# A third buffer for the expert blocks' gate and up weights, and another order of the loads

**Profile.** How to read it: one execution, slowest core, us unless ns; L and a number is a source line. 1 busy time by engine, 2 the same in 40 slices (tenths; PEclk the granted TensorE clock), 3 DMA queues, 4 the chain that set the end, 5 groups by cost and what they waited for, 6 DMA issues and landing times.

```text
span 2767.8 us, 40890 instructions
## 1 busy us (share of the span) xinstructions
PE 2461.5 (89%) x13984; PEld 2055.9 (74%) x13984; DVE 1506.8 (54%) x3071; ACT 1054.1 (38%) x2637; POOL 757.6 (27%) x689
## 2 busy tenths in 40 slices
PE   4799999998999969979899999978999999988886
PEld 2677777777877758858689889836777777777665
DVE  4777777776321132353455555655777777762112
ACT  2344444443211115534455555414444444431111
POOL 5443333332200022223211111004444444312002
PEclk7899999998999978979899999978999999989998
DMA  6422222011368830002111101001000000107775
GB/s 185 116 72 72 72 72 72 27 36 33 106 215 286 271 121 1 1 23 76 35 32 35 40 27 40 19 0 36 27 27 27 27 27 27 36 1 251 283 283 198
DMA packets 121212, 230.46 MB, mean 83 GB/s; under 512 B 11019, under 2 KB 62347, under 8 KB 120232
## 3 DMA queue, kind: packets, MB, share of 16 engines
q1 hardware_dynamic: 110084, 193.89, 21.6%
q0 software_dynamic: 11040, 35.40, 4.0%
HBM read 199.37 MB, written 47.19 MB: 89 GB/s over the span
## 4 chain that ended last, share of the span: by engine, by line
PE 59%; DVE 16%; issue 8%; DMA 7%; ACT 4%; POOL 3%; SPq 1%; DVEq 0%; ACTq 0%; POOLq 0%
PE bank L673 30%; PE bank L816 6%; PE bank L947 5%; DVE turned L1564 4%; DMA blk_gu<-in_L_gu 3%; PE bank L804 3%; PE bank L714 2%; PE bank L960 2%; DMA blk_gu<-gu_flat 2%; DVE nmax L1599 2%; DVE qb L1564 2%; DVE x L1542 2%; PE bank L688 1%; ACT sq L1176 1%; DVE ctx_lo L1619 1%
## 5 line engine op out<-in xcount | busy, mean ns | idle before, releaser
L1234 ACT ACTIVATE probs<-bank,nmax 112x375 f32<-112x375 f32 x384 | 220.3, 574 | 550.4 <-DVE nmax L1599 550.4
L816 PEld LDWEIGHTS bank<-probs_t,kv_r 125*128 125x128 f32 x2304 | 309.2, 192 | 59.2 <-issue 51.0
L1987 POOL TENSOR_TENSOR qb<-qb,turned 128x448 f32<-128x448 f32 x192 | 224.1, 1182 | 400.2 <-DVE turned L1564 400.2
L1599 DVE TENSOR_REDUCE nmax<-bank 112x1 f32<-112x375 f32 x384 | 208.3, 543 | 207.0 <-PE bank L673 203.8
L816 PE MATMUL bank<-probs_t,kv_r 125*128 125x112 f32 x2304 | 316.8, 274 | 0.5 <-DVE ctx_lo L1619 0.5
L947 PE MATMUL bank<-xt_blk,blk_gu 128*128 128x128 f32 (+1 forms) x1936 | 232.5, 280 | 51.9 <-DMA blk_gu<-in_L_gu 30.8
L947 PEld LDWEIGHTS bank<-xt_blk,blk_gu 128*128 128x128 f32 (+1 forms) x1936 | 223.2, 190 | 63.1 <-DMA blk_gu<-in_L_gu 37.1
L804 PEld LDWEIGHTS bank<-ident,probs 112*125 112x125 f32 x1152 | 172.9, 188 | 122.5 <-DVE probs L1607 79.8
L1542 DVE TENSOR_TENSOR x<-x,bank 128x448 f32<-128x448 f32 x416 | 249.0, 614 | 18.0 <-PE bank L673 15.1
L1607 DVE TENSOR_SCALAR probs<-probs,prec 112x375 f32<-112x375 f32 x384 | 234.4, 611 | 13.5
L804 PE MATMUL bank<-ident,probs 112*125 112x112 f32 x1152 | 195.9, 279 | 34.3 <-DVE probs L1607 32.2
(11 more groups left out here) (236 smaller groups left out, 5302.0 us busy)
## 6 DMA issues: line engine op xcount, KB each, us to landing
blk_gu<-in_L_gu SPq DMA_DIRECT2D x29, 1024.0 KB, 7.4
blk_gu<-gu_flat SPq DMA_DIRECT2D x21, 1408.0 KB, 8.1
w_vo<-in_L_vo SPq DMA_DIRECT2D x48, 320.0 KB, 2.9
blk_dn<-in_L_dn SPq DMA_DIRECT2D x29, 512.0 KB, 4.0
x_blk<-xg SPq DMA_DIRECT2D x50, 256.0 KB, 7.9
yg<-y_blk POOLq DMA_DIRECT2D x50, 256.0 KB, 5.1
w_q<-in_L_q SPq DMA_DIRECT2D x48, 256.0 KB, 3.2
gu_flat<-in_L_gu SPq DMA_DIRECT2D x22, 512.0 KB, 5.3
```

Source lines behind the costliest of these rows:

```text
L816: mm = pe.matmul(bank[7][:, (b % BH) * S:(b % BH + 1) * S], kv_r[:, b, c, :], probs_t[:, b % 2, c, :], start=(c == 0), stop=(c == KC - 1))
L1234: act.activation(probs[:, b % 2, :], bank[4 + b % 2][0:S, 0:L], ACT.Exp, bias=nmax[:, b:b + 1], scale=1.0, accum_out=psum_e[:, b:b + 1]).t ...
L1599: dve.tensor_reduce(nmax[:, b:b + 1], bank[4 + b % 2][0:S, 0:L], AX_X, ALU.max, negate=True)\
L1987: gp.tensor_tensor(qb[:, c, half(h)], qb[:, c, half(h)], turned[:, c, :], ALU.add)\
```

**Timings so far.**

| what | value |
|---|---|
| median of 3 runs | 2767.06 us |
| profiled execution, its own time | 2769.65 us |
| its span | 2767.8 us |
| TensorE busy | 2461.5 us (89%) |
| gate and up products of the blocks (L947), TensorE busy | 232.5 us |
| `blk_gu` loads of layer 3, issue to landing, median | 7.4 us |
| `blk_gu` loads of layer 0, issue to landing, median | 8.1 us |
| `x_blk` loads, issue to landing, median | 7.9 us |
| granted TensorE clock, mean | 0.947 of full |

**Reference program.**

```
g = silu(x @ w_gate[e]) * (x @ w_up[e])          # per token and chosen expert e
y = sum over the 2 chosen e of weight[e] * (g @ w_down[e])
x = x + y + shared(x)
```

**Change tried.** The gate and up weights get three buffers per layer in place of two; the third lies over `w_gu` and `w_dn`. Block j uses buffer j modulo 3, and its load waits for the products of block j-3. The order of issue becomes that in which TensorE lets buffers go: tokens of block j+2, gate and up weights of block j+3, down weights of block j+1. The sizes and number of the loads and all computation stay.

```diff
+NGU = 3
-        blk_gu, blk_dn = [[None, None] for _ in GLU_E], [[None, None] for _ in GLU_E]
+        blk_gu, blk_dn = [[None] * NGU for _ in GLU_E], [[None, None] for _ in GLU_E]
...
+        for n in range(2):
+            with nc.sbuf_tensor(f"blk_gu2_{n}", BLK_GU[n], F32) as blk_gu[n][2]:
+                pass
         w_gu = sb("w_gu", [P, 2, 2 * C, P])
         w_dn = sb("w_dn", [P, 2, D + 1])
...
-                    J, e = j + BLOCKS_AT[n], owners[j]
+                    J = j + BLOCKS_AT[n]
+                    e = owners[j] = sp.value_load(owner_i[n][0:1, j:j + 1], min_val=0, max_val=GLU_E[n] - 1)
                     if j == 1:
                         sp.wait_ge(shared_read, n + 1)
-                    if j > 1:
-                        sp.wait_ge(blk_up, 2 * (J - 1))
+                    if j >= NGU:
+                        sp.wait_ge(blk_up, 2 * (J - NGU + 1))
...
+                gate_up(0)
+                down(0)
+                sp.wait_ge(scattered, 16 * TOP * B * (n + 1))
+                tokens(0)
+                tokens(1)
+                gate_up(1)
+                gate_up(2)
+                down(1)
                 for j in range(NBLK[n]):
-                    owners[j] = sp.value_load(owner_i[n][0:1, j:j + 1], min_val=0, max_val=GLU_E[n] - 1)
-                    gate_up(j)
-                    if j == 0:
-                        down(0)
-                        sp.wait_ge(scattered, 16 * TOP * B * (n + 1))
-                        tokens(0)
-                    if j + 1 < NBLK[n]:
-                        tokens(j + 1)
-                    if j:
-                        down(j)
+                    if j + 2 < NBLK[n]:
+                        tokens(j + 2)
+                    if j + NGU < NBLK[n]:
+                        gate_up(j + NGU)
+                    if j and j + 1 < NBLK[n]:
+                        down(j + 1)
...
-                    pe.wait_ge(blk_gu_in[J % 2], 16 * (J // 2 + 1))
+                    pe.wait_ge(blk_gu_in[J % NGU], 16 * (J // NGU + 1))
...
-                    w = blk_gu[n][j % 2]
+                    w = blk_gu[n][j % NGU]
```

More of the change, by code:

```diff
@@ L376, in build @@
         shared_read = sem("shared_read")
-        blk_gu_in = [sem(f"blk_gu_in{k}") for k in range(2)]
+        blk_gu_in = [sem(f"blk_gu_in{k}") for k in range(NGU)]
         blk_dn_in = [sem(f"blk_dn_in{k}") for k in range(2)]
@@ L539, in gate_up @@
                 def gate_up(j):
-                    J, e = j + BLOCKS_AT[n], owners[j]
+                    J = j + BLOCKS_AT[n]
+                    e = owners[j] = sp.value_load(owner_i[n][0:1, j:j + 1], min_val=0, max_val=GLU_E[n] - 1)
                     if j == 1:
                         sp.wait_ge(shared_read, n + 1)
-                    if j > 1:
-                        sp.wait_ge(blk_up, 2 * (J - 1))
+                    if j >= NGU:
+                        sp.wait_ge(blk_up, 2 * (J - NGU + 1))
                     if n == 0:
-                        sp.dma_start(blk_gu[n][j % 2][:, :, :], gu_flat[:, :, bass.ds(e * F, F)])\
-                          .then_inc(blk_gu_in[J % 2], 16)
+                        sp.dma_start(blk_gu[n][j % NGU][:, :, :], gu_flat[:, :, bass.ds(e * F, F)])\
+                          .then_inc(blk_gu_in[J % NGU], 16)
                     else:
-                        sp.dma_start(blk_gu[n][j % 2][:, :, :].rearrange("p (t c) f -> p t (c f)", t=2),
+                        sp.dma_start(blk_gu[n][j % NGU][:, :, :].rearrange("p (t c) f -> p t (c f)", t=2),
                                      glu_gu[n][bass.ds(e * 2, 2)].rearrange("t p c f -> p t (c f)"))\
-                          .then_inc(blk_gu_in[J % 2], 16)
+                          .then_inc(blk_gu_in[J % NGU], 16)
                 def down(j):
```

**After the run.** Run time went down by 0.72%.

The kernel takes 2745.28 us (median of 4 runs, 2744.96 to 2747.96), against 2764.49 us before (4 runs, one more than above, 2760.75 to 2769.48). The ratio is 0.9928, 95% interval 0.9908 to 0.9947: faster by 0.5 to 0.9%. By the ratio the time is 0.9928 x 2764.49 = 2744.6 us, just under the low end of the forecast range, 2745; the median itself lies just inside it. The profiled execution took 2747.96 us, with a span of 2746.2 us where the one before had 2767.8.

The account below looks back on a forecast made before the run. The prediction took the last layer's blocks as bound by a two-block loop through SyncE and the load; 17.6 us there plus 1.4 in layer 0, less 2 for stalls, gave 2750 us, between 2745 and 2758.

Parts of the forecast that it names:

- the loop of two blocks in layer 3: Layer 3's blocks: SyncE and the gate and up load set 7.35 us a step; without the wait 6.70, at most 17.6 us less.
- layer 0 gives about 1.4 us: Layer 0's blocks: 19 steps take 178.14 us where 19 x 9.30 would be 176.7, so about 1.4 us to gain.
- the deduction for stalls of the transfers: Weight transfers in the last layer's blocks: 314 GB/s needed at a share of 0.88, some stalls likely, 2 us off the gain.
- its sum of 19.0 us: Gain in the blocks of both layers before the deduction: 17.6 us in the last layer and 1.4 us in layer 0.
- the way to a slower time: Each layer's start: third load fills the queue, about 5 us delay, transfers at their old rate, about 2777 us; chance of slower 0.02.
- a further block of time: Gate and up loads: the change gives each one more block of time, besides taking 3.03 us out of the loop.

**Why the prediction was right about the cause, and its gain 2 us too small.**

**The main cause.** SyncE issues its loads strictly in program order. In the order before, the load of the next block's gate and up weights stood behind a down load whose buffer came free only after TensorE's down product, so the gate and up load left about 3 us after its own buffer was free, and TensorE then waited for it. Issuing it first is the whole gain: with the new order and only the two old buffers the kernel took 2746.82 us against 2767.93 for the kernel before, ratio 0.9915 (0.9898 to 0.9932), and with the full change, in another set of runs, 2745.28 against 2764.49, ratio 0.9928 (0.9908 to 0.9947); with the third buffer and the old order it took 2766.45 us, ratio 0.9994 (0.9979 to 1.001). With the old order and two gate and up buffers, but a third buffer for the down weights, so that SyncE hardly waits there (1.2 us in all, where it was 119.8), it took 2747.22 us, ratio 0.9916 (0.99 to 0.9933).

**Right: the loop of two blocks in layer 3, and the pace after it.** The forecast said that a loop through SyncE and the load held these blocks, and that without it TensorE would go from block to block in 6.70 us in place of 7.35. It did, in every step: 27 steps took 180.86 us for a forecast 180.9, 17.7 us less than before.

**Right: layer 0 gives about 1.4 us.** It gave 1.3. Its blocks already took 9.38 us each, with 9.30 where TensorE sets the pace, so there was almost no time to win.

**Wrong by 2 us: the deduction for stalls of the transfers.** The forecast took 2 us off its sum of 19.0 us, because the transfers would have to run at 314 GB/s, with an estimated share of 0.88, and some stalls seemed likely. They ran at that rate, at a higher share, and TensorE waited for no load. Two windows from 2540 to 2690 us (busy time and instructions of TensorE, its weight loads, VectorE, ScalarE and GpSimd; granted clock, DMA share and GB/s at the end), first of before:

```profile
2540.00:2690.00 150.00, 124.62 (x817) 99.94 (x816) 22.26 (x40) 19.73 (x41) 10.79 (x20) 0.98 0.79 284
```

then of after:

```profile
2540.00:2690.00 150.00, 133.13 (x897) 106.21 (x896) 25.18 (x45) 22.18 (x45) 12.46 (x23) 1.00 0.92 315
```

The rate rose from 284 to 315 GB/s and the share from 0.79 to 0.92, not 0.88: without gaps that share would make an estimated 342 GB/s, where the forecast had 357. TensorE's waits before the gate and up products from 2530 to 2700 us, before:

```profile
PE bank L947 <- DMA blk_gu<-in_L_gu: 26.9, 20, 2.3
PE bank L947 <- issue: 2.2, 3, 0.7
```

and after:

```profile
PE bank L956 <- issue: 18.3, 25, 0.7
```

What is left is 0.73 us a block, in which ScalarE copies the turned tokens (0.60 us). The blocks thus gave the full 19.0 us (17.7 + 1.3), and the medians differ by 2764.49 - 2745.28 = 19.2. With the deduction left out the forecast would have been 2767.06 - 19.0 = 2748.1 us.

**Wrong by 2.6 us: the base, and a range too narrow for it.** The forecast of 2750 us, between 2745 and 2758, started from 2767.06, the median of the kernel before in three runs. With a fourth run it was 2764.49, and it was 2767.93 in 13 other runs that spread from 2759.16 to 2774.34. From 2764.49 the full 19.0 us lead to 2745.5; the time by the ratio, 2744.6, is 0.9 us below that, which no run assigns to a cause. The low end of the range, 2745, lay only 3 us under 2748.1, less than the spread of the base asks for.

**Right to refuse: the way to a slower time.** The forecast named one, about 2777 us: the third load delays each layer's start by about 5 us, while the transfers stay at 286 GB/s. The rate was no limit: the same loads ran at 315 GB/s when they were asked for earlier, and the median gate and up load in layer 3 took 5.3 us where it had taken 7.4. Nor was the start delayed: the new order issues both first tokens ahead of the second and third gate and up loads, and layer 3's first tokens landed in 2.77 us after and 2.74 before.

**Not separated in the forecast: the part of the buffer and the part of the order.** It said that the change takes the 3 us out of the loop and gives each load a further block of time. Only the first of the two does work here: with two buffers in the new order the step was 6.70 us as well. Without the 3 us, a loop of about 3.8 us of products, 0.5 us to the issue and 7.6 us of transfer is an estimated 11.9 us, already below TensorE's own 2 x 6.70 = 13.4 us, so a further block of time has nothing left to hide.

The Trainium skill, page "Perfetto Trace Analysis", section "Identifying Performance Opportunities", says that the same gap coming back over a stretch of a kernel can mean that there is no room for the next tile, and names the number of buffers. Here gaps of up to 2.3 us came back 20 times in 170 us, and a third buffer for these very weights left them in place (19 times, up to 2.2 us). A third buffer for the other weights, those that SyncE was waiting for, removed them, and so did the order without any buffer. The same section's advice to look up which instruction releases the wait is what finds this. The Trainium skill, page "Trainium Kernel Development and Optimization", section "Best Practices", asks for double buffers to overlap transfers with compute; here two were enough once the order was right, with 6.70 us a block for two buffers as for three.

**What to carry to other kernels.**

When one engine issues several streams of loads in program order, look at which line that engine waits on, not only at which load the compute waits for: a load whose buffer is free can stand behind another one's wait. Put the issues in the order in which the consumer frees the buffers, and only then count buffers; a further buffer behind the same wait moves no load. A step that the trace already showed without the wait, 6.70 us, was a good forecast of the step after. The rate it asked of the transfers, 314 GB/s, was below what their busy share allowed: 286 GB/s at a share of 0.80, an estimated 357 without gaps.

**What the runs showed beyond that.**

A late load can cost more than its wait. In the profile before, TensorE's clock fell in the blocks of layer 3; the timeline there:

```profile
2561.46 5.47 PE L947 MATMUL bank<-xt_blk,blk_gu 128*128 128x128 f32 x32 [2.34 <-DMA blk_gu<-in_L_gu]
...
2569.81 3.81 PE L947 MATMUL bank<-xt_blk,blk_gu 128*128 128x128 f32 x32 [0.73 <-issue]
...
2657.24 5.47 PE L947 MATMUL bank<-xt_blk,blk_gu 128*128 128x128 f32 x32 [2.01 <-DMA blk_gu<-in_L_gu]
...
2673.62 3.84 PE L947 MATMUL bank<-xt_blk,blk_gu 128*128 128x128 f32 x32 [2.06 <-DMA blk_gu<-in_L_gu]
```

After 2.34 us of idling the same 32 instructions took 5.47 us, not 3.81, and the mean granted clock from 2561 to 2567 us was 0.72 of full, so part of that time was at 1.2 GHz and part at 2.4. The Trainium skill, page "TensorE: Matmul & The Clock Gate", section "What's actually happening", states that the clock has only these two levels; the windows here give means and cannot show the levels one by one. The same 32 instructions were as slow again at 2657 us, after 2.01 us of idling, but not at 2673 us after 2.06 us, so the length of the wait alone does not settle it. With the third buffer and the old order, where the late loads stayed, these products were slow three times from 2530 to 2700 us. The two in the kernel before cost 2 x 1.66 = 3.3 us, close to a fifth of the 17.7 us that layer 3 gave back; the other 14.4 us were waits (29.1 us over 23 blocks before, 18.3 us over 25 after, which is 0.53 us a block or 14.4 over 27). From 2540 to 2690 us, all three kernels without late loads had a granted clock of 1.00. The low clock is not gone from them: it was 0.62 to 0.66 from 2512 to 2521 us, at the start of layer 3's blocks, where their first gate and up products took 6.6 to 6.8 us; the two kernels with late loads took 5.2 there, and no run says why.

The kernels in which TensorE sets the pace also repeat better: their 4 runs each spread over 3.0, 1.4 and 1.8 us. The kernel before spread over 8.7 us in 4 runs and 15.2 us in 13, and the one with the third buffer alone over 11.3 us in 10. That a loop through a transfer takes over the transfer's changes from run to run would explain it. So would falls of the clock that differ in number: of the 13 runs, the fastest (2759.16 us) had the highest mean granted clock, 0.950, and the two slowest (2774.04 and 2774.34) had 0.944 and 0.946. No run here isolates either.
